# Global attention layer: first sequence by halves, band mask made later, exponentials before copies, split operands for queries and keys

**Profiler page.** How to read it: one execution, slowest core, us unless ns; L and a number is a source line. 1 busy time by engine, 2 the same in 40 slices (tenths; PEclk the granted TensorE clock), 3 DMA queues, 4 the chain that set the end, 5 groups by cost and what they waited for, 6 DMA issues and landing times.

```text
span 1530.0 us, 44446 instructions
## 1 busy us (share of the span) xinstructions
PE 1448.6 (95%) x15904; PEld 1184.4 (77%) x15904; DVE 1330.8 (87%) x3294; ACT 1224.8 (80%) x3857; POOL 1022.9 (67%) x1013
## 2 busy tenths in 40 slices
PE   5999996999999999999889989999999999998997
PEld 3777774788888888888778867888888888876886
DVE  4787776999999999999868779999999999995776
ACT  3667664889999999999844468999999999996886
POOL 4344345888888888888522178888888888881555
PEclk9999998999999999999999999999999999998999
DMA  5100000112222222222121112222222222211222
GB/s 161 29 1 1 1 5 6 41 45 45 45 45 45 45 45 59 45 45 45 36 60 41 28 28 53 45 46 45 45 45 45 57 48 45 45 44 28 46 74 70
DMA packets 125817, 66.09 MB, mean 43 GB/s; under 512 B 89460, under 2 KB 108832, under 8 KB 125600
## 3 DMA queue, kind: packets, MB, share of 16 engines
q1 hardware_dynamic: 125600, 63.24, 17.9%
HBM read 8.92 MB, written 4.19 MB: 9 GB/s over the span
## 4 chain that ended last, share of the span: by engine, by line
DVE 40%; PE 39%; issue 12%; ACT 7%; POOL 1%; ACTq 0%; POOLq 0%; DVEq 0%
DVE wnegmax L987 11%; DVE sums L961 10%; DVE region L971 10%; PE PS L1202 7%; PE PS L1461 5%; PE PS L1204 5%; ACT region L601 5%; PE PS L1203 5%; PE PS L1270 5%; PE PS L1240 4%; DVE region L982 3%; PE PS L1255 2%; PE PS L1223 2%; DVE hT_lo L953 2%; DVE ys L1005 2%
## 5 line engine op out<-in xcount | busy, mean ns | idle before, releaser
L459 POOL TENSOR_TENSOR rr<-ss,half_neg 128x16 f32<-128x16 f32 x128 | 372.9, 2913 | 144.2 <-DVE region L982 143.1
L618 ACT ACTIVATE region<-PS,wnegmax 128x128 f32<-128x128 f32 x1024 | 367.0, 393 | 1.1 <-DVE wnegmax L987 1.1
L437 POOL TENSOR_TENSOR region<-region 128x512 f32<-128x512 f32 x256 | 323.2, 1283 | 21.6 <-DVE region L1105 16.4
L971 DVE TENSOR_TENSOR region<-PS,tab 128x1024 f32<-128x1024 f32 x254 | 310.2, 1221 | 23.2 <-ACT region L601 9.4
L618 ACT ACTIVATION_READ_ACCUMULATOR region<-PS,wnegmax 128x1 f32 x1024 | 237.9, 232 | 0.0
L1202 PE MATMUL PS<-w_qkv_hi,hT_hi 128*128 128x512 f32 x384 | 177.3, 462 | 24.5 <-DVE hT_lo L953 14.0
L601 ACT ACTIVATE region<-PS 128x512 f32<-128x512 f32 x254 | 152.7, 602 | 46.0 <-PE PS L1204 45.6
L998 DVE TENSOR_TENSOR region<-region,PS 128x512 f32<-128x512 f32 x256 | 175.8, 687 | 8.8
L987 DVE TENSOR_REDUCE wnegmax<-PS 128x4 f32<-128x512 f32 x256 | 174.5, 682 | 4.5 <-PE PS L1379 4.5
L1339 PE MATMUL PS<-ident,region 128*128 128x128 f32 x1024 | 154.6, 274 | 6.8 <-DVE region L998 5.0
L633 ACT ACTIVATE region<-PS 128x512 f32<-128x512 f32 x256 | 155.9, 610 | 5.4 <-PE PS L1339 5.4
(11 more groups left out here) (142 smaller groups left out, 3257.9 us busy)
## 6 DMA issues: line engine op xcount, KB each, us to landing
region<-region SPq DMA_DIRECT2D x254, 128.0 KB, 2.3
xs<-in_L_attn_x SPq DMA_DIRECT2D x8, 512.0 KB, 4.0
region<-ys SPq DMA_DIRECT2D x128, 32.0 KB, 1.7
region<-ys SPq DMA_DIRECT2D x32, 128.0 KB
out<-ys SPq DMA_DIRECT2D x16, 256.0 KB, 2.4
region<-ys SPq DMA_DIRECT2D x128, 28.0 KB, 1.8
region<-ys SPq DMA_DIRECT2D x32, 112.0 KB
region<-ys SPq DMA_DIRECT2D x128, 3.8 KB, 2.0
```

What stands on the lines that cost most here:

```text
L437: return pool.tensor_tensor(halves(rsum[:, s * INNER:(s + 1) * INNER]), halves(terms[:, s, 0, :]), halves(terms[:, s, 1, :])[:, :, ::-1, : ...
L459: pool.tensor_tensor(rr[:], ss[:, t % 2, :], half_neg[:], ALU.pow).then_inc(S["rr_ok"], 1)
L618: last = A(wprob[:, r, g, :], bank(3 + r, P, g * P), ACT.Exp, bias=wnegmax[:, h:h + 1], accum_out=wrowsum[:, u, 4 * r + g:4 * r + g + 1])
L971: V.tensor_tensor(terms[:, s].rearrange("p a (h d) -> p a h d", d=DH), bank(s).rearrange("p (h d) -> p h d", d=DH).unsqueeze(1).broadcast_ ...
```

**Timings so far.**

| | before |
|---|---|
| median of 3 runs | 1530.47 us (1528.55 to 1531.31) |
| profiled execution, its own time | 1531.77 us |
| its span in the trace | 1530.0 us |
| TensorE busy | 1448.6 us (95%) |
| VectorE busy | 1330.8 us (87%) |
| ScalarE busy | 1224.8 us (80%) |
| GpSimd busy | 1022.9 us (67%) |

**Task.**

```python
def _L0_attn_ref(x, W, b):                 # x: 8 sequences x 1024 tokens x 128, float32
    qkv = jnp.einsum('btc,cd->btd', x, W) + b
    q, k, v = jnp.split(qkv, 3, axis=-1)
    weights = jnp.einsum('btc,bTc->btT', q, k) * (1.0 / math.sqrt(128))
    logits = jnp.where(jnp.tril(ones) == 0, -9e15, weights)
    return jnp.einsum('btT,bTc->btc', _softmax(logits), v)

x = x + _layernorm(_L0_attn_ref(_layernorm(x), W, b))      # the global layer
x = x + _layernorm(_L0_ffn_ref(_layernorm(x), ...))        # 2 layers of windowed attention and a gated feed-forward
```

**Patch.** The first sequence is loaded first and in two halves, each with its own statistics and norms. GpSimd makes the `band` mask in six parts, one in each of the global layer's slots 8 to 13. The input weights for queries and keys, and the turned rows of each sequence, get a rounded high part and a low part, and the four query and key pieces become three-pass products. In the attention loop ScalarE takes the next exponentials before it copies a piece out. The first sequence's values come out after the first row maximum, and TensorE turns the identity 16 times before the first piece and 6 times before the third.

```diff
+        xT_hi, xT_lo = w_qkv_hi[:, 0:SEQ], w_qkv_lo[:, 0:SEQ]
+        w_in_hi, w_in_lo = w_1_hi[:, 0:2 * DIM], w_1_lo[:, 0:2 * DIM]
...
         def _(sp):
+            sp.dma_start(xs[:, 0:GT, :], x_t[0][:, 0:GT, :]).then_inc(S["x_first"], DMA)
+            sp.dma_start(xs[:, GT:TPB, :], x_t[0][:, GT:TPB, :]).then_inc(S["x_ld"], DMA)
             sp.dma_start(w_in[:], W).then_inc(S["w_in_ld"], DMA)
...
         def _(pool):
...
-            n = 4
-            for lo in (0, WINDOW):
-                for kind, own in ((0, 1), (1, 0), (2, 0)):
...
-            pool.wait_ge(S["zeroed"], 5)
-            for n in range(2):
+            pool.memset(band[:], 0.0).then_inc(S["iota0"], 1)
+            pool.memset(ys[:, :, :].rearrange("p (n i) c -> p n i c", n=BATCH)[:, :, 0, :], 0.0).then_inc(S["iota0"], 1)
+            pool.wait_ge(S["zeroed"], 3)
+            for n, cols in enumerate((slice(0, GT), slice(GT, TPB), slice(0, TPB))):
                 pcount[0] = n
-                rsqrt(rstd[:], mv[:, :, 1], ("n_mv", n + 1), "n_rstd", TPB)
+                rsqrt(rstd[:, cols], mv[:, cols, 1], ("n_mv", n + 1), "n_rstd", cols.stop - cols.start)
+            def band_part(k, s):
...
             for p in range(2, SLOTS // 2 - 1):
                 for u in range(2):
                     slot_norms(2 * p + u, u, 2 * p + u - 2)
+                    if 4 <= p < 7:
+                        band_part(2 * (p - 4) + u, 2 * p + u)
...
         def _(act):
...
                 if j < 2:
+                    A(xT_hi[:, c], bank(ps), ACT.Copy).then_inc(S["ch_hi"], 1)
                     done = A(xT[:, c], bank(ps), ACT.Copy)
...
                     A(pT[:, 0:n], bank(4, n), ACT.Copy).then_inc(S["a_pt_a"], 1)
+                    if not (last and i == TPB - 1):
+                        first_exps(g + 1, (i + 1) % TPB)
                     if not last and i < 6:
                         piece_out(bt + 1, 1 - u, i, 7)
-                    if not (last and i == TPB - 1):
-                        first_exps(g + 1, (i + 1) % TPB)
...
         def _(dve):
+            def x_low(q, h):
+                c = slice(h * BANK, (h + 1) * BANK)
+                dve.wait_ge(S["ch_hi"], 2 * q + h + 1)
+                dve.wait_ge(S["ch_a"], 6 * q + h + 1)
+                V.tensor_tensor(xT_lo[:, c], xT[:, c], xT_hi[:, c].bitcast(f32), ALU.subtract).then_inc(S["ch_lo"], 1)
...
-            sequence_stats(0)
-            sequence_norm(0)
+            first_stats(0)
+            first_stats(1)
+            sequence_norm(0, range(0, GT))
+            sequence_norm(0, range(GT, TPB))
+            dve.wait_ge(S["w_in_ld"], 3 * DMA)
+            V.tensor_copy(w_in_hi, w_in[:, 0:2 * DIM]).then_inc(S["w_in_ok"], 1)
+            dve.wait_ge(S["w_in_ok"], 1)
+            V.tensor_tensor(w_in_lo, w_in[:, 0:2 * DIM], w_in_hi.bitcast(f32), ALU.subtract).then_inc(S["w_in_ok"], 1)
+            V.tensor_scalar(b_col[:, 0:1], b_col[:, 0:1], ATT_SCALE, None, ALU.mult).then_inc(S["a_bcol"], 1)
+            for h in range(2):
+                x_low(0, h)
             sequence_stats(1)
...
             sequence_norm(1)
-            for j in range(2):
-                v_out(0, 0, j, 6 + j)
...
                     if not (last and i == TPB - 1):
                         first_rowmax(g + 1, (i + 1) % TPB)
+                    if not last and i in (1, 2):
+                        x_low(bt + 1, i - 1)
...
             first_rowmax(0, 0)
+            for j in range(2):
+                v_out(0, 0, j, 6 + j)
...
         def _(pe):
...
                 elif j < 6:
                     if not alone or j == 2:
                         pe.wait_ge(S["ch_a"], 6 * q + j)
-                    s = (j - 2) // 2
-                    done = mm(bank(ps), w_in[:, s * DIM:(s + 1) * DIM], xT[:, h * BANK:(h + 1) * BANK],
-                              start=True, stop=True)
+                    pe.wait_ge(S["ch_lo"], 2 * q + h + 1)
+                    s, c = (j - 2) // 2, slice(h * BANK, (h + 1) * BANK)
+                    n = slice(s * DIM, (s + 1) * DIM)
+                    done = three_passes(bank(ps), w_in_hi[:, n], w_in_lo[:, n], xT_hi[:, c], xT_lo[:, c])
...
+            def keep_busy(n):
+                for _ in range(n):
+                    tr(bank(7, P), ident[:], ident[:])
+            keep_busy(16)
             for j in range(8):
+                if j == 2:
+                    keep_busy(6)
+                    pe.wait_ge(S["w_in_ld"], 3 * DMA)
+                    pe.wait_ge(S["w_in_ok"], 2)
                 piece(0, 0, j, j, alone=True)
```

More of the change, by code:

```diff
@@ L174, in build_program @@
         turned = (5, 2)
-        names = """consts iota0 h_go w_in_ld tab_part w_part wa_ld wf_ld x_ld zeroed n_step n_mv n_rstd ln_step ln_mv ln_rs x1_step a_xn ch_ps
+        names = """consts iota0 h_go w_in_ld w_in_ok ch_hi ch_lo x_first band_ok tab_part w_part wa_ld wf_ld x_ld zeroed n_step n_mv n_rstd ln_step ln_mv ln_rs x1_step a_xn ch_ps
             ch_a ch_v a_sc a_nm a_exp a_pt a_pt_a a_pt_v a_pv a_o a_oap a_bcol dve_step pool_step stream h_ld0
@@ L261, in load_ff_weights @@
                 load("wf_ld", loads)
-            for n in range(BATCH):
-                if n:
-                    sp.wait_ge(S["x_ld"], DMA * n)
+            for n in range(1, BATCH):
+                sp.wait_ge(S["x_ld"], DMA * n)
                 sp.dma_start(xs[:, n * TPB:(n + 1) * TPB, :], x_t[n]).then_inc(S["x_ld"], DMA)
-                if n == 0:
-                    load_attention_weights(0)
+            load_attention_weights(0)
             sp.dma_start(base[:, :, 0:2, :], xpos[:, :, 0:2, :]).then_inc(S["consts"], DMA)
@@ L361, in _ @@
             pool.memset(causal[:], 0.0).then_inc(S["iota0"], 1)
-            pool.memset(band[:], 0.0).then_inc(S["iota0"], 1)
             pool.memset(half_neg[:], -0.5)
@@ L367, in _ @@
             pool.memset(eps[:], LN_EPS).then_inc(S["zeroed"], 1)
-            pool.memset(ys[:, :, :].rearrange("p (n i) c -> p n i c", n=BATCH)[:, :, 0, :], 0.0).then_inc(S["zeroed"], 1)
-            pool.wait_ge(S["iota0"], 3)
+            pool.wait_ge(S["iota0"], 2)
             pool.affine_select(out=ident[:], in_=ident[:], compare_op=ALU.not_equal, fill=1.0, base=0,
@@ L399, in rsqrt @@
                 pool.tensor_tensor(dst, dst, half_neg[:, 0:n], ALU.pow).then_inc(S[done], 1)
-            POOL_A = 2 + 3 * SLOTS
             def pstep(k):
@@ L405, in _ @@
             pcount = [0]
-            pool.wait_ge(S["zeroed"], 5)
-            for n in range(2):
+            pool.memset(band[:], 0.0).then_inc(S["iota0"], 1)
+            pool.memset(ys[:, :, :].rearrange("p (n i) c -> p n i c", n=BATCH)[:, :, 0, :], 0.0).then_inc(S["iota0"], 1)
+            pool.wait_ge(S["zeroed"], 3)
+            for n, cols in enumerate((slice(0, GT), slice(GT, TPB), slice(0, TPB))):
                 pcount[0] = n
-                rsqrt(rstd[:], mv[:, :, 1], ("n_mv", n + 1), "n_rstd", TPB)
+                rsqrt(rstd[:, cols], mv[:, cols, 1], ("n_mv", n + 1), "n_rstd", cols.stop - cols.start)
+            def band_part(k, s):
+                pool.wait_ge(S["ln_rs"], s + 1)
+                lo, kind, own, n = (k // 3) * WINDOW, k % 3, (1, 0, 0)[k % 3], 5 + 2 * k
+                rows = band[lo:lo + WINDOW, kind, :].rearrange("p (h s c) -> p h s c", h=HEADS // 2, c=WINDOW)
+                pool.wait_ge(S["iota0"], n)
+                pool.affine_select(out=rows[:, :, own, :], in_=rows[:, :, own, :], compare_op=ALU.is_ge, fill=BAND_NEG, base=0,
+                                   pattern=[[0, HEADS // 2], [-1, WINDOW]], channel_multiplier=1).then_inc(S["iota0"], 1)
+                if kind < 2:
+                    pool.affine_select(out=rows[:, :, 1 - own, :], in_=rows[:, :, 1 - own, :], compare_op=ALU.is_ge,
+                                       fill=BAND_NEG, base=0, pattern=[[0, HEADS // 2], [1, WINDOW]],
+                                       channel_multiplier=-1).then_inc(S["iota0"], 1)
+                else:
+                    pool.memset(rows[:, :, 1 - own, :], BAND_NEG).then_inc(S["iota0"], 1)
+                pool.wait_ge(S["iota0"], n + 2)
+                if k == 5:
+                    pool.sem_inc(S["band_ok"], 1)
             def slot_norms(s, u, applied):
-                r, m, step = rstd3[:, u, :], nmean3[:, u, :], 2 + 3 * s
+                r, m, step = rstd3[:, u, :], nmean3[:, u, :], 3 + 3 * s
                 if applied is not None:
@@ L521, in _ @@
             A = act.activation
-            act.wait_ge(S["zeroed"], 5)
+            act.wait_ge(S["zeroed"], 3)
             A(warm[:], eps[:, 0:1], ACT.Exp)
@@ L772, in v_out, with first_stats, sequence_norm @@
                                 bv_all[:].unsqueeze(1).broadcast_to([P, 4, DIM]), ALU.add).then_inc(S["ch_v"], 1)
+            def first_stats(h):
+                dve.wait_ge(S["x_ld" if h else "x_first"], DMA)
```

(16 more changed lines are left out.)

**Predicted.** The prediction took one chain through the first sequence to bound the start and TensorE the loop. From 1530.5 us, less 5 (start), less 4.5 (shorter pieces), plus 3 (added copies), it forecast 1524.0 us, between 1519.0 and 1528.0 us.

**Outcome.** The edit hardly moved the run time (-0.17%).

| | before | after |
|---|---|---|
| median (20 runs each) | 1530.85 us (1528.39 to 1533.09) | 1528.24 us (1524.28 to 1531.51) |
| profiled execution, its own time | 1531.77 us | 1531.51 us |
| its span | 1530.0 us | 1529.7 us |
| TensorE, VectorE busy | 1448.6, 1330.8 us | 1450.6, 1341.0 us |
| ScalarE, GpSimd busy | 1224.8, 1022.9 us | 1228.4, 1026.9 us |

The ratio of the changed kernel to the one before is 0.9983, with a 95% interval of 0.9976 to 0.9989: about 2.6 us faster, where 6.5 us had been forecast. The profiled execution of after is the slowest of its 20, so its span is not the place to read the gain; the positions inside the global layer are.

A forecast was written before the change was run, and what follows sets the result against it.

The forecast's parts named there:

- the earlier start: First sequence: statistics from about 4 us, first row maximum at about 19.5 us instead of 25.30; about 5 us gained.
- ScalarE copies that the split operands add: Loop, shortest tiles: two more 0.60 us copies per sequence make TensorE wait 0.4 to 0.5 us, some 3 us in all.
- the second term: Loop: query and key pieces fall from 0.86 to about 0.70 us; 28 x 0.16 = 4.5 us gained.
- premise that the loop hangs on TensorE: Loop: TensorE runs without a gap in the chain of waits but for stretches of a few hundredths of a microsecond.
- strongest way to the other side: Loop: added copies and low parts stall TensorE about 2 us in each of seven sequences, near 1535 us; slower: chance 0.04.
- Moving the exponentials ahead: Loop, ScalarE: the exponentials were not late, so taking them earlier earns little; no size given.
- late mask parts: Global layer, GpSimd: making the mask later costs GpSimd time it has; no term in the sum.

**Why the prediction was right and wrong.**

The forecast was 6.5 us faster, out of three terms: 5 us from the earlier start, 4.5 us from shorter query and key pieces in the loop over the sequences, and 3 us lost to ScalarE copies that the split operands add. Measured were 2.6 us. The direction was right; the step that failed is the second term, with its premise that the loop hangs on TensorE, so that each 0.16 us saved in a piece counts. Nothing of the 4.5 us came.

**Main cause: the split operands for queries and keys buy nothing in the loop and cost time in two places.** A piece (one of the four query and key products made per sequence) fell from 0.86 to 0.70 us, as forecast, but it lies between the turning (transposing) of a tile's probabilities and their product with the values, and that product waits for ScalarE's copy of the turned probabilities. In the fourth tile of a sequence it took 1.30 us from the turns to the product before and after. With a fourth pass added to every piece of the loop, so that a piece lasts as long as before, the period (the time from one sequence to the next) was 28.54 us against 28.53 us: the 4.5 us were never there. With the split operands alone taken out of the changed kernel it took 1524.19 us, a ratio of 0.9950 to the kernel before, against 0.9983 for the change as a whole. The two places show there: the period fell to 28.05 us, and the first row maximum came at 16.62 us and not at 19.30 us.

**What misled.** The forecast read the loop as full on TensorE, because the chain of waits showed gaps of only a few hundredths of a microsecond. That was a tie: in the kernel before, the copy ran from 174.69 to 175.29 us, and the product started at 175.35 us, 0.86 us behind the start of the piece. The profile of before told it in another row, the waits of the weight loads between 40 and 235 us (waiter, releaser: us in total, times, longest; L1270 is the product with the values, L563 the copy):

```profile
PEld PS L1270 <- ACT region L563: 23.5, 41, 0.9
...
PE PS L1270 <- ACT region L563: 2.2, 4, 0.7
```

The product with the values shows 2.2 us of waits on the matmul side and 23.5 us on the weight-load side. The matmul side counts the piece that is running out as busy: the piece in that tile is recorded to 175.51 us, past the start of the product. In the kernel after, where these lines are L1295 and L566, the two sums were

```profile
PEld PS L1295 <- ACT region L566: 19.5, 41, 0.9
...
PE PS L1295 <- ACT region L566: 5.5, 18, 0.7
```

and with the fourth pass (L1297) they were

```profile
PEld PS L1297 <- ACT region L566: 13.8, 36, 0.9
...
PE PS L1297 <- ACT region L566: 4.0, 11, 0.7
```

The longer piece only shortens these waits, by 7.2 us in all, while the period stays.

The Trainium skill, on the page "Trainium Kernel Development and Optimization" under Best Practices, advises judging the distance to the limit by MFU (the share of the peak arithmetic that is used) and by how busy the weight loads are, not by how busy the matmuls are. This case's trace agrees as far as the weight loads go: before, between 40 and 235 us, matmuls were busy for 190.6 us and weight loads for 138.6 us.

**The start was forecast rightly, with its size a little low.** The first row maximum was put at 19.5 us and came at 19.30 us, of 25.30 us before. By the mask product (the last of the scores) of the fourth tile 4.2 us of it are left in the profiled execution, where TensorE ran at a granted clock of 0.50 after standing idle for 2 us. In the kernel with the fourth pass, whose start is the same and whose clock stayed full, the fourth tile's mask product came at 24.74 us, of 30.36 us before: 5.6 us, against the 5 us of the forecast. One part of this gain the forecast did not name. In the kernel before, TensorE stood idle until 15.02 us, and the start's four query and key pieces took 4.94 us (17.76 to 22.70 us), with the first products 0.85 us apart and the last 0.43 us. As plain products in the changed kernel, where 22 turns of the identity give TensorE work from 4.23 us on, they took 3.51 us (10.85 to 14.36 us). The granted clock is given as 1.00 in both stretches, and no run takes out the identity turns, the loading in halves or the later mask alone, so how the gain divides among them is not shown.

**The added copies were sized about rightly.** The forecast was 0.4 to 0.5 us of waiting per sequence, in the shortest tiles. The 0.04 us that it read there as a wait for ScalarE stand in the chain of waits as issue (time in which the engine waited for nothing that the profile shows), but the weight load of that product, at 169.58 us, is released by ScalarE's copy. The period grew by 0.40 us, in the second tile, and moving the high part to VectorE took 0.50 us of stall away there and gave 0.3 us back as later row maxima. The outcome named as the strongest way to the other side, 2 us of stall in each of seven sequences, did not come.

**Moving the exponentials ahead earns little, as the forecast said.** With plain products, which leave the new order in the loop, the period was 28.05 us against 28.13 us before: 0.07 us a sequence for what is left of the change in the loop.

**The late mask parts were said to cost GpSimd time that it has; that is open.** In the second sequence, where they are made, 0.4 us are lost once, also with plain products (8.54 us ahead of the kernel before at its fourth tile, 8.17 us at its fifth). In the trace of the kernel with plain products this loss lies ahead of the first mask part, which begins at 50.39 us: ScalarE and VectorE wait 0.38 and 0.77 us for norms that GpSimd began at 48.70 us, 0.50 us behind the aggregates that they need (48.20 us), where in the kernel before it was 0.15 us (56.64 to 56.79 us). What held GpSimd up there no run shows, and no run took the parts away.

The sum by measured terms: 5.6 us from the start, less six sequences at 0.40 us, less 0.4 us in the second sequence, is 2.8 us, beside 2.6 us between the medians.

**What to carry to other kernels.**

Work that an engine does while it waits for another engine's copy is free as long as it ends before that copy: here pieces of 0.70 us and of about 0.87 us gave the same period. Making it shorter only uncovers the wait. Before a gain is counted on an engine that looks full, look at what releases the instruction behind the shortened one, on the weight-load side too, and take the difference to that release, not the whole saving. Price the preparation of split operands, on every engine that makes them, against that difference.

**What the runs showed of the hardware.**

The same stretch of TensorE idleness at the start, from about 18 to 20 us, was followed by 3 us at a granted clock of 0.50 (1.2 GHz) in the profiled execution of the changed kernel and by a full clock (2.4 GHz) in those of the kernel with a fourth pass in each piece and the one with the high part made by VectorE. The Trainium skill, "TensorE: Matmul & The Clock Gate", under "Part 1: The HAM clock gate", says that how many products run at the low clock when a kernel begins differs from run to run of the same kernel. These traces show something like it at another place, behind an idle stretch inside the kernel: three kernels with the same idle stretch met two clocks. Whether one kernel differs so from run to run, one profile of each does not show.

Behind the global layer, where all kernels run the same code, the profiled executions took from 1283.5 us (with identity turns through the idle stretch, 1523.5 - 239.97) to 1288.3 us (changed kernel, 1529.7 - 241.39). In the first 30 us of that stretch the mean granted clock was 0.83 in the one and 0.72 in the other; no run shows how much of the spread this makes. The spread is larger than the gain in question, so positions inside the changed layer settled what the medians alone left blurred.
